# Rebuilding the five engine orders of a convolution kernel: more of the softmax on GpSimd, 20 convolution strips on VectorE

**Profile.** The page is one execution under the profiler, slowest core; times in us unless marked ns, Lnnn a source line. Parts: engine busy times, 40 slices in busy tenths (PEclk is TensorE's granted clock), DMA queues, the critical chain, the costliest instruction groups (busy, mean ns, idle before and its releaser), DMA issues.

```text
span 560.3 us, 5958 instructions; the slowest of 8 cores (554.7 to 560.3 us)
## 1 busy us (share of the span) xinstructions
PE 449.5 (80%) x1616; PEld 236.9 (42%) x1616; DVE 477.8 (85%) x549; ACT 352.1 (63%) x483; POOL 397.6 (71%) x397
## 2 busy tenths in 40 slices
...
GB/s 145 79 85 0 74 141 40 181 25 0 78 98 50 70 120 5 37 40 141 39 39 64 69 53 53 13 5 105 105 33 63 128 7 15 32 32 26 13 84 78
...
## 3 DMA queue, kind: packets, MB, share of 16 engines
...
## 4 chain that ended last, share of the span: by engine, by line
PE 32%; DVE 15%; POOL 13%; issue 11%; DMA 6%; ACT 4%; SPq 2%; DVEq 0%; ACTq 0%; POOLq 0%
PE acc L1244 14%; PE bc L1227 7%; DVE prod L1105 6%; POOL prod L886 5%; DMA part_stash<-part 4%; PE bc L1264 4%; PE side L1203 4%; POOL att L590 3%; POOL part L599 3%; DMA stack<-part 2%; DVE strip L1134 2%; ACT part L621 2%; POOL att L583 2%; DVE acc L1134 2%; PE side L1185 1%
## 5 line engine op out<-in xcount | busy, mean ns | idle before, releaser
L1244 PE MATMUL acc<-prod,wo 128*128 128x392 f32 x518 | 209.6, 507 | 14.4 <-POOL prod L886 8.0
L1105 DVE TENSOR_TENSOR prod<-bc,VAL 128x784 f32<-128x784 f32 x192 | 180.1, 961 | 11.7 <-PE bc L1227 10.0
L886 POOL TENSOR_TENSOR prod<-prod 128x392 f32<-128x392 f32 x125 | 130.8, 1058 | 25.4 <-DVE prod L1105 24.8
L1227 PE MATMUL bc<-stack,sel 128*128 128x392 f16 x432 | 108.8, 344 | 34.7 <-DVE prod L1105 27.4
L1244 PEld LDWEIGHTS acc<-prod,wo 128*128 128x128 f32 x518 | 93.8, 193 | 64.2 <-POOL prod L886 18.2
L893 POOL TENSOR_TENSOR X<-X,signed 96x448 f32<-96x448 f32 x80 | 92.7, 1161 | 13.8 <-ACT X L1014 7.7
L1227 PEld LDWEIGHTS bc<-stack,sel 128*128 128x128 f16 x432 | 39.7, 100 | 113.6 <-DVE prod L1105 49.3
L599 POOL TENSOR_TENSOR part<-att,part 108x504 f16<-108x504 f32 (+1 forms) x36 | 57.9, 1617 | 30.8 <-ACT part L621 17.1
L1022 ACT ACTIVATE signed<-XP,taps 96x448 f32<-96x448 f32 x72 | 47.2, 662 | 39.5 <-POOL X L893 39.0
L1203 PE MATMUL side<-pooled,wa 96*108 96x392 f32 (+1 forms) x108 | 57.3, 645 | 13.2 <-ACT VAL L621 6.1
L621 ACT ACTIVATE part<-att 108x1260 f16<-108x1260 f32 (+1 forms) x21 | 50.8, 2431 | 20.9 <-DVE att L590 13.6
...
...
## 6 DMA issues: line engine op xcount, KB each, us to landing
...
```

Source lines behind the costliest of these rows:

```text
L886: nc.gpsimd.tensor_tensor(p[:, 0, :], p[:, 0, :], p[:, 1, :], ALU.add).then_inc(done("gpsimd", ("pre",)), 1)
L1105: nc.vector.tensor_tensor(prod[:, slot_no(i, g) % PRODUCTS, :, :].rearrange("c a (i j) -> c a i j", j=WIN), b, v, ALU.mult).then_inc(done( ...
L1227: last = nc.tensor.matmul(banks(i, g)[0:LANES, a, 0:UNIT], sel[:, which, :], stack[h][:, qi, ki * TAPS + kj, si:si + HALF, sj:sj + WIN], s ...
L1244: last = nc.tensor.matmul(acc[0:LANES, 0:UNIT], wo[:, :], prod[:, slot_no(i, g) % PRODUCTS, a, :], start=first, stop=s == LAST[c] and a == ...
```

**Timings so far.**

| what | value |
|---|---|
| time, median of 3 runs (lowest to highest) | 559.31 us (559.22 to 560.91) |
| span of the profiled execution (core 3, the slowest; others from 554.7) | 560.3 us |
| mean granted TensorE clock, core 3 | 0.892 |
| TensorE matmul busy | 449.5 us (80%), 1616 instructions |
| VectorE (DVE) busy | 477.8 us (85%), 549 instructions |
| ScalarE (ACT) busy | 352.1 us (63%), 483 instructions |
| GpSimd (POOL) busy | 397.6 us (71%), 397 instructions |
| chain that ended last | TensorE 32%, VectorE 15%, GpSimd 13%, issue 11%, DMA 6%, ScalarE 4% |

**Task.**

```python
def _L0_conv_ref(x, W_v, W_a, b_a, W_o, b_o):
    ...
    v_un = v_patch.transpose(0, 1, 3, 2, 4, 5).reshape(b, h * w, KK, HEADS, hd).transpose(0, 3, 1, 2, 4)
    x_pool = x.reshape(b, h, STRIDE, w, STRIDE, c).mean(axis=(2, 4))
    a = x_pool @ W_a + b_a
    a = a.reshape(b, h * w, HEADS, KK, KK).transpose(0, 2, 1, 3, 4)
    a = jax.nn.softmax(a * scale, axis=-1)
    out = jnp.einsum('bnpqk,bnpkd->bnpqd', a, v_un)
    ...
    folded = folded.at[:, ii[:, :, None, None], jj[None, None, :, :], :].add(out)
    y = folded[:, PAD:PAD + hh, PAD:PAD + ww, :]
    return y @ W_o + b_o
...
x = x + _L0_conv_ref(_gn(x), L0_conv_W_v, L0_conv_W_a, L0_conv_b_a, L0_conv_W_o, L0_conv_b_o)
x = x + _L1_conv_ref(_gn(x), L1_conv_w)
```

**Patch.** No function is changed. The five strings are new: who does a step, and in what order. Counted from the strings:

| steps | before | after |
|---|---|---|
| `sub`, VectorE / GpSimd | 29 / 43 | 11 / 61 |
| `mul`, VectorE / GpSimd | 33 / 39 | 8 / 64 |
| `low`, VectorE / GpSimd | 36 / 36 | 16 / 56 |
| `tap` on VectorE (8 a strip) | 120 | 160 |
| `ptap` on GpSimd, and `signed` on ScalarE | 80 | 32 |
| `conv` on TensorE (3 a strip), `join` on VectorE | 9, 3 | 12, 4 |
| `pre` on GpSimd | 125 | 127 |
| `logr`, ScalarE / VectorE | 65 / 7 | 59 / 13 |
| `Vr`, ScalarE / VectorE | 28 / 4 | 23 / 9 |
| `high`, ScalarE / VectorE | 21 / 3 | 19 / 5 |
| `pa`, VectorE / GpSimd | 1 / 7 | 4 / 4 |
| `warm` on TensorE (matmuls whose result is not used) | 52 | 29 |

The strips on GpSimd are now 1.2, 2.2, 3.2 and 4.2 (image, strip), on TensorE 3.5, 3.3, 4.3 and 4.5. Of the order: two `bcast` and two `add` now often stand together on TensorE where they alternated; some `pre` steps on GpSimd stand out of number order; loads, stores and stacks are reordered on SyncE.

```diff
--- before.py
+++ after.py
@@ -83,171 +83,164 @@
 TENSOR = """
...
-out:2.3 add:3.61 ow:4.6 add:3.62 out:2.4 add:3.63 warm:3.0-4 ga1:3 warm:3.5-6 ow:4.7 out:2.5 warm:3.7-12 gb1:3
-warm:3.13 out:2.6 warm:3.14-16 ga1:4 warm:3.17-20 conv:3.1.0 conv:3.0.0 conv:3.1.1 gb1:4 conv:3.0.1 conv:3.1.2
-conv:3.0.2 conv:4.3.0 out:3.0 conv:4.3.1 out:3.1 conv:4.3.2 out:3.2 warm:3.21-22 out:3.3 warm:3.23-29 out:3.4
-warm:3.30-33 out:3.5-6 out:4.0-6
...
+add:3.63 ow:4.6 ow:4.3 warm:3.0 ow:4.5 ga1:3 warm:3.1 ow:4.7 ow:4.4 warm:3.2 out:2.3 warm:3.3 gb1:3 warm:3.4-6 ga1:4
+out:2.6 warm:3.7-10 conv:3.5.0-2 gb1:4 conv:3.3.0 out:3.5 out:3.1 conv:3.3.1-2 out:3.0 conv:4.3.0-1 out:3.2 out:3.6
+conv:4.5.0 out:3.4 out:3.3 conv:4.5.1-2 out:4.2 out:4.1 conv:4.3.2 out:4.5 out:4.0 out:4.3 out:4.6 out:4.4
 """
 SCALAR = """
...
-logr:3.0.4-5 high:2.1.1 signed:1.1.0 ctr:1.0 signed:1.1.1 rim:1.1 pctr:1.1 pctr:1.3 pctr:1.2 signed:1.1.2 xout:2.0.0
-signed:1.1.3 pctr:1.4 logr:3.0.6 signed:1.1.4-5 logr:3.0.7 signed:1.1.6-7 ctr:1.5 signed:1.2.0-3 xout:2.0.1
...
+sq1:1.0 gb1r:1 logr:3.0.0 logr:3.0.8 rim:1.0-1 pctr:1.2 logr:3.0.6 signed:1.2.0 ctr:1.0 signed:1.2.1 logr:3.0.3
+signed:1.2.2 logr:3.0.5 xout:2.0.0 signed:1.2.3 logr:3.0.1 signed:1.2.4 logr:3.0.7 signed:1.2.5 high:2.1.2
...
 """
 VECTOR = """
...
-pa:0.0 pb:0.0 max:0.0.0-1 sub:0.0.0 sub:0.0.3 sub:0.0.2 sub:0.0.5 pb:1.0 max:0.0.2 sum:0.0.0 sub:0.0.7 inv:0.0.0
-sum:0.0.1 Vr:0.0.0 inv:0.0.1 mul:0.0.2 sum:0.0.2 logr:1.0.1 inv:0.0.2 low:0.0.0 mul:0.0.6 logr:1.0.4 mul:0.0.8
-low:0.0.3 low:0.0.2 logr:1.0.6 low:0.0.5 low:0.0.7-8 pb:0.1 max:1.0.0-1 sub:1.0.1 sub:1.0.4 sub:1.0.2 max:1.0.2
-logr:0.1.2 sub:1.0.7 sum:1.0.0-2 inv:1.0.0-1 mul:1.0.1 inv:1.0.2 high:1.0.0 mul:1.0.4 mul:1.0.7-8 low:1.0.0
...
-product:2.19-20 tap:1.5.0 product:2.21 tap:1.5.1 product:2.22 tap:1.5.2 yadd:2.0.1 product:2.23 tap:1.5.3-4
-product:2.24 tap:1.5.5 product:2.25 tap:1.5.6 product:2.26 tap:1.5.7 product:2.27-28 tap:1.6.0 product:2.29
-tap:1.6.1-2 yadd:2.0.2 product:2.30 tap:1.6.3 product:2.31 max:3.0.0-2 product:2.32 yadd:2.0.3 product:2.33-34
...
+pa:0.0 logr:0.0.7 max:0.0.0 max:0.0.2 sub:0.0.1 sub:0.0.6 Vr:0.0.0 max:0.0.1 sum:0.0.0 sub:0.0.4 inv:0.0.0 sum:0.0.2
+inv:0.0.2 logr:1.0.0 mul:0.0.7 logr:1.0.2 logr:1.0.1 sum:0.0.1 logr:1.0.6 inv:0.0.1 Vr:0.0.3 low:0.0.8 low:0.0.7
+max:1.0.1 max:1.0.0 sub:1.0.4 sub:1.0.0 max:1.0.2 sum:1.0.1 sub:1.0.7 inv:1.0.1 sub:1.0.6 mul:1.0.5 sum:1.0.2
+sum:1.0.0 inv:1.0.2 inv:1.0.0 pa:1.1 mul:1.0.1 mul:1.0.0 logr:0.1.7 low:1.0.4 logr:0.1.4 low:1.0.0 logr:0.1.3 pb:1.1
...
+tap:1.3.0 product:2.34 tap:1.3.1 inv:3.0.2 tap:1.3.2 product:2.35-36 tap:1.3.3 sum:3.0.0 tap:1.3.4 product:2.37-38
+tap:1.3.5 inv:3.0.0 tap:1.3.6 product:2.39-40 tap:1.3.7 product:2.41-42 tap:1.4.0-1 product:2.43 tap:1.4.2
+product:2.44 tap:1.4.3 product:2.45 tap:1.4.4 product:2.46-47 yadd:2.1.0 tap:1.4.5-6 product:2.48-50 tap:1.4.7
...
 """
 GPSIMD = """
...
-norm0:0 pa:1.0 sub:0.0.1 sub:0.0.4 pa:0.1 sub:0.0.6 sub:0.0.8 norm0:1 mul:0.0.0-1 mul:0.0.3-5 low:0.0.1 mul:0.0.7
-low:0.0.4 low:0.0.6 pa:1.1 sub:1.0.0 sub:1.0.3 sub:1.0.5-6 sub:1.0.8 mul:1.0.0 mul:1.0.2-3 mul:1.0.6 mul:1.0.5
-low:1.0.1 low:1.0.7 low:1.0.4 pb:1.1 sub:0.1.0 sub:0.1.2 sub:0.1.6 sub:0.1.4-5 mul:0.1.0 mul:0.1.2 pre:1.0-4
...
-norm1:1 pre:2.6 mul:2.1.3 mul:2.1.5 pre:2.9 centre:1 low:2.1.3 pre:2.10-11 ptap:1.1.0-1 pre:2.14 ptap:1.1.2-3
-pre:2.16 ptap:1.1.4-7 ptap:1.2.0-2 pre:2.22 ptap:1.2.3-4 pre:2.24 ptap:1.2.5-6 pre:2.26 ptap:1.2.7 ptap:1.3.0-1
-pre:2.29 pb:3.1 ptap:1.3.2 pre:2.31 ptap:1.3.3 sub:3.0.0 ptap:1.3.4 sub:3.0.1 ptap:1.3.5 sub:3.0.3 pre:2.33-34
...
-ptap:2.4.6-7 pre:3.49-51 ptap:2.6.0 pre:3.52-56 ptap:2.6.1-2 pre:3.58 pre:3.60 ptap:2.6.3 pre:3.61-62 ptap:2.6.4-5
-pre:3.63 ptap:2.6.6-7 norm1:3 centre:3 ptap:3.3.0 norm1:4 ptap:3.3.1-2 centre:4 ptap:3.3.3-7 ptap:3.6.0-7
-ptap:4.4.0-7
+pb:0.0 norm0:0 pa:1.0 pb:1.0 pa:0.1 sub:0.0.0 sub:0.0.2 sub:0.0.8 sub:0.0.7 norm0:1 sub:0.0.5 sub:0.0.3 mul:0.0.2
+mul:0.0.0-1 mul:0.0.8 mul:0.0.6 low:0.0.1-2 low:0.0.0 low:0.0.6 mul:0.0.3-4 pb:0.1 mul:0.0.5 sub:1.0.3 sub:1.0.5
+sub:1.0.2 low:0.0.5 low:0.0.4 sub:1.0.8 low:0.0.3 sub:1.0.1 mul:1.0.4 mul:1.0.3 mul:1.0.2 mul:1.0.8 mul:1.0.7
...
+pre:2.4 low:2.1.1 pre:2.5 mul:2.1.8 pre:2.7 low:2.1.3 norm1:1 pre:2.9 centre:1 pre:2.10 pre:2.8 pre:2.11 mul:2.1.6
+ptap:1.2.0 pre:2.13 ptap:1.2.1 pre:2.14-15 ptap:1.2.2 low:2.1.2 pre:2.16-17 ptap:1.2.3 mul:2.1.7 ptap:1.2.4 low:2.1.0
+pre:2.22 low:2.1.8 low:2.1.7 pre:2.21 ptap:1.2.5 low:2.1.6 sub:3.0.3 sub:3.0.5 pre:2.25-26 sub:3.0.0 sub:3.0.4
...
+pre:3.32 pre:3.34 pre:3.33 pre:3.35-43 pre:3.45-58 pre:3.60-62 norm1:3 centre:3 ptap:3.2.0-2 norm1:4 ptap:3.2.3
+centre:4 ptap:3.2.4-7 ptap:4.2.0-7
 """
```

More of the change, by code:

```diff
@@ L85 @@
 SYNC = """
[L86 to L95, removed]
+load:0.4 load:0.2 load:0.6 load:0.3 load:0.1 load:0.5 load:0.0 setup:0.1 load:1.4 load:1.2-3 setup:0.0 load:1.5-6
@@ L103 @@
[L103 to L107, removed]
@@ L178 @@
+outr:4.1-2 outr:4.5 outr:4.0 outr:4.3 outr:4.6 outr:4.4
 """
 VECTOR = """
[L180 to L183 removed]
@@ L184 @@
-low:1.0.2 Vr:0.1.1 low:1.0.6 Vr:0.1.2 low:1.0.3 Vr:0.1.3 low:1.0.5 low:1.0.8 logr:0.1.7 normed:1.1 max:0.1.0
-max:0.1.2 max:0.1.1 sub:0.1.8 sub:0.1.1 sub:0.1.7 sub:0.1.3 logr:1.1.3-4 sum:0.1.0 sum:0.1.2 inv:0.1.0 inv:0.1.2
-product:1.0-1 mul:0.1.6 product:1.2-4 mul:0.1.8 product:1.5 mul:0.1.7 product:1.6 high:0.1.0 product:1.7-8 sum:0.1.1
-product:1.9 inv:0.1.1 product:1.10 mul:0.1.4 product:1.11 low:0.1.1 product:1.12 max:1.1.0 product:1.13-14
-yadd:1.0.0 product:1.15 sub:1.1.2 sub:1.1.1 product:1.16-17 sum:1.1.0 product:1.18-19 inv:1.1.0 product:1.20
@@ L189 @@
-mul:1.1.2 product:1.21 yadd:1.0.1 product:1.22-24 low:1.1.1 max:1.1.2 product:1.25-26 sub:1.1.8 product:1.27
-max:1.1.1 product:1.28 sum:1.1.2 yadd:1.0.2 product:1.29-30 sum:1.1.1 product:1.31 inv:1.1.2 inv:1.1.1 mul:1.1.6-7
-mul:1.1.4-5 yadd:1.0.3 high:1.1.1 low:1.1.8 low:1.1.4-5 low:1.1.7 max:2.0.0-1 sub:2.0.2-3 sub:2.0.5 max:2.0.2
-sub:2.0.6 sub:2.0.8 product:1.32 sum:2.0.0 product:1.33 inv:2.0.0 product:1.34-35 mul:2.0.1 product:1.36-37
-sum:2.0.1 product:1.38 inv:2.0.1 product:1.39-40 mul:2.0.4 product:1.41-42 low:2.0.2 product:1.43 low:2.0.3
@@ L194 @@
-product:1.44-45 low:2.0.5 product:1.46-47 yadd:1.1.0 sum:2.0.2 product:1.48 inv:2.0.2 product:1.49-50 mul:2.0.8
-max:2.1.0 product:1.51-52 low:2.0.7-8 sub:2.1.2 yadd:1.1.1 product:1.53-56 max:2.1.2 product:1.57 sub:2.1.8
-product:1.58 sub:2.1.7 max:2.1.1 product:1.59-60 sub:2.1.5 sum:2.1.0 yadd:1.1.2 product:1.61-62 inv:2.1.0 sum:2.1.2
-product:1.63 product:2.0 inv:2.1.2 sum:2.1.1 yadd:1.1.3 low:2.1.2 product:2.1-4 inv:2.1.1 mul:2.1.8 product:2.5-6
-low:2.1.6-7 product:2.7 mul:2.1.4 product:2.8-10 low:2.1.4-5 product:2.11 tap:1.0.0 product:2.12-13 tap:1.0.1
@@ L204 @@
-inv:3.0.0 product:2.39-40 mul:3.0.0 product:2.41 mul:3.0.2 product:2.42 sum:3.0.1 product:2.43 inv:3.0.1
-product:2.44 mul:3.0.3-4 product:2.45-46 yadd:2.1.0 product:2.47 sum:3.0.2 product:2.48 inv:3.0.2 product:2.49
-mul:3.0.7-8 product:2.50-51 low:3.0.4 product:2.52 low:3.0.7 product:2.53-54 low:3.0.5 yadd:2.1.1 product:2.55
-tap:1.6.5 product:2.56 tap:1.6.6 product:2.57-58 tap:1.6.7 max:3.1.0 product:2.59-61 yadd:2.1.2 product:2.62
-max:3.1.2 product:2.63 product:3.0 max:3.1.1 sum:3.1.0 yadd:2.1.3 inv:3.1.0 product:3.1-2 mul:3.1.2 sum:3.1.2
@@ L209 @@
-sum:3.1.1 inv:3.1.2 inv:3.1.1 product:3.3-4 low:3.1.1 product:3.5 mul:3.1.8 mul:3.1.7 mul:3.1.4 mul:3.1.3 mul:3.1.5
-product:3.6-9 low:3.1.4 product:3.10-13 low:3.1.3 product:3.14 low:3.1.5 product:3.15 yadd:3.0.0 low:3.1.7
-product:3.16-17 tap:2.0.0 product:3.18-20 tap:2.0.1 product:3.21 tap:2.0.2 product:3.22 yadd:3.0.1 product:3.23
-oadd:4.0 tap:2.0.3 product:3.24-25 tap:2.0.4 product:3.26 tap:2.0.5 product:3.27-28 oadd:4.1 tap:2.0.6 product:3.29
-yadd:3.0.2 product:3.30 tap:2.0.7 product:3.31-32 tap:2.2.0 product:3.33 tap:2.2.1 product:3.34 yadd:3.0.3 oadd:4.2
@@ new lines @@
+low:1.0.3 max:0.1.1 low:1.0.8 Vr:0.1.3 low:1.0.6 max:0.1.2 max:0.1.0 low:1.0.2 sum:0.1.1 inv:0.1.1 logr:1.1.5
+mul:0.1.4 logr:1.1.4 sum:0.1.2 inv:0.1.2 logr:1.1.1 mul:0.1.8 sum:0.1.0 product:1.0 inv:0.1.0 product:1.1-2 max:1.1.0
+Vr:1.1.1 Vr:1.1.3 product:1.3-4 sub:1.1.0 product:1.5-6 max:1.1.2 product:1.7 sum:1.1.0 product:1.8-9 inv:1.1.0
+low:0.1.0 product:1.10-12 pa:2.0 product:1.13-15 yadd:1.0.0 max:1.1.1 product:1.16 high:1.1.0 product:1.17-18
+sum:1.1.2 sum:1.1.1 inv:1.1.2 inv:1.1.1 product:1.19-20 logr:2.0.0 product:1.21 pa:2.1 yadd:1.0.1 product:1.22-23
@@ new lines @@
+low:1.1.5 product:1.24 low:1.1.4 high:1.1.2 product:1.25-26 low:1.1.8 product:1.27-29 yadd:1.0.2 product:1.30-31
+max:2.0.0-1 sub:2.0.0 max:2.0.2 yadd:1.0.3 sum:2.0.0 product:1.32-36 sum:2.0.1 product:1.37-38 inv:2.0.0 product:1.39
+sum:2.0.2 product:1.40-42 high:2.0.0 product:1.43 inv:2.0.2 low:2.0.1 product:1.44-46 yadd:1.1.0 product:1.47 Vr:2.0.3
+product:1.48 high:2.0.2 inv:2.0.1 low:2.0.7 product:1.49-50 mul:2.0.3 product:1.51-52 mul:2.0.4 high:2.0.1
```

(36 more changed lines are left out.)

183 lines of the change are left out of this document (103 added, 80 removed).

**After the run.** The edit saved 6.9% of the run time.

The kernel after takes 522.07 us, median of 4 runs (520.39 to 524.35), against 560.11 us for the kernel before timed beside it: a ratio of 0.9315, 95% interval 0.9273 to 0.9357, or 38 us faster. The prediction was 548 us, with 536 to 561 us as the range. The profiled execution has a span of 518.6 us on its slowest core, core 7 (the fastest is 511.7 us, mean clocks 0.897 to 0.914); in the kernel before it was core 3 with 560.3 us.

The account below looks back on a forecast made before the run. VectorE was taken to bound the kernel where the change acts. Gains of 2 us ahead of the first product, 7 beside the first products and 4 in later halves, less 2 in the tail, sum to 11 us: 548 us, range 536 to 561.

Parts of the forecast that it names:

- The direction: Whole kernel: predicted faster, with chances of 0.80 for faster, 0.07 for the same and 0.13 for slower.
- VectorE's total: Whole kernel: VectorE sheds 72 us of softmax passes, gains 27 us of taps and an estimated 12 us more, net 33 us less.
- beside the first products I count half, 7 us: Beside the first 32 products of image 1: VectorE sheds about 14 us, of which half, 7 us, comes off the time.
- nearly one for one: Where the change acts: work VectorE sheds comes off the end time almost fully, as long as GpSimd keeps up.
- Ahead of the first product: Before image 1's first product: VectorE sheds about 14 us, but GpSimd's added 25 us and other limits leave 2 us gained.
- GpSimd's load: Whole kernel: GpSimd gains 77 us of softmax passes and loses 56 us of taps, 21 us more of 398.
- The rival of the prediction: Halves of image 2: full GpSimd delays `pre` and `low`; three 5 us waits give 563 us; slower had chance 0.13.
- The later halves and the tail: Behind the first 32 products: later halves give 4 us, the tail takes 2 us back.

**Why the prediction was wrong.**

The measured time, 522 us, lies below the whole range of 536 to 561 us. The direction and VectorE's total were right; the gain was taken three and a half times too small, mainly because no term stood for the new order.

**Main cause.** The largest part of the gain is the new order of the early steps and not the moved work; no single part makes all of it. In the kernel before, the stage from the first product of image 1 to the first of its second half took 98.2 us, now it takes 72.1. With the engines of before put back for images 0 and 1 and the new order kept, it took 75.0 us and the kernel 0.9474 of the time of before (0.9315 with both); with the new engines for these images and the old order it stayed at 98.9 us and the kernel took 1.024. So some 23 us are order in this one stage. About 6 of them are paid ahead of it, where the new order puts work that stood in it: the first product came 6.1 us later with the order alone. What is left, 17 us of the 41.7 us between the two profiled executions, is idle time of VectorE that the order took away. The moved work of images 0 and 1 takes another 11 us off up to that point in the new order (8.9 us in the kernel's time), and the later strings, order and moved work together, the last 13.

The old order had a stall in this stage: SyncE issued the transfer that frees a weight buffer behind a step that waited for another transfer to land, at 154.1 us though it was ready at 147.9, and VectorE stood 9.2 us and GpSimd 13.8 us, in order, at the first step that wanted the buffer, until 168.1 us.

**The step that failed: "beside the first products I count half, 7 us".** That term was worked out from VectorE's work alone, and the stage gave 26.1 us. VectorE's work in it fell by 10.5 us, not by the 14 counted; but VectorE was also idle in 25.5 us of it, and a stretch in which the engine is busy 87 of 115 us isn't bounded by its work. The forecast said that what VectorE sheds there comes off "nearly one for one" and took half of it here; the reordering itself was put at nothing, without a look at what ends VectorE's idle time. Moving the transfer and one piece of softmax ahead, on the same engines, made the kernel before 7.3 us faster, and bringing the last third of that softmax forward as well made it 10 us faster (that step's own share is within the noise), with the stage 11 us shorter and what lies behind it unchanged (347.0 us in both). Putting only the transfer back behind its neighbour in the kernel after cost 7.1 us. What of the order brings the other 12 us of this stage wasn't isolated: 4 of them go with work that VectorE does earlier, 8 with less idle time; in the trace the softmax of the next half begins at 118.4 us instead of 137.9. TensorE's granted clock in the stage went from 0.85 to 0.93, and its share wasn't separated either.

**VectorE's sum: right, but not the price of time.** 33 us less were counted and 31.8 measured. The split was off: 14 us ahead of the first product and 14 in the stage behind it were counted and 7.3 and 10.5 measured, with 14.3 instead of 10 in the later halves (the forecast's own counts by stage add up to 36 us, not 33). That the work itself bought little early on shows when it alone is taken away: with the new engines for images 0 and 1 in the old order VectorE did 13.5 us less up to the first product of image 1's second half and the kernel became 13 us slower.

**Ahead of the first product: 2 us counted, 2.3 measured.** The size was right by luck, as two larger terms cancel: with the old engines in the new order the first product came at 121.2 us, so the order costs 6.1 us there and the engines give 8.4.

**GpSimd's load: wrong in sign.** 21 us more were counted and 18 less measured. The 63 softmax passes that came over cost it 43 us and not 77, since its passes became cheaper (`low` 1617 to 1226 ns, of which 151 ns is that more of the pieces are small ones). The rival of the prediction, GpSimd holding up the later halves to 563 us, therefore had no ground: in the two halves of image 2 it works 56.8 and 47.1 us, not about 65, and they are 4.8 and 6.7 us shorter than before.

**The later halves and the tail: 2 us counted, 13 measured.** The second half of image 1 and the two halves of image 2 became 5.1, 4.8 and 6.7 us shorter, about as much as VectorE's busy time in them fell (3.8, 4.0 and 6.0), which is what a stage does in which VectorE is idle under 6 us of 60. All halves behind the first of image 1 were counted at 4 us together. The two halves of image 3 gave 4.9 and 0.7 back (in the first of them VectorE is idle 7.2 us against 1.0 before), and the tail is 2.3 us shorter where 2 us longer was forecast. With the old order and the old engines from 183 us on, the first half of image 2 and the second went back to 64.7 and 60.9 us, as before, so their gain belongs to the later strings; which of their changes brings it was not tried.
